# Casts of the maxima's parts as two-input operations, and eight pairs of maxima moved among the first batch's scores

## The edit

In `max_parts` the two copies that round f32 to bf16 become a maximum of the tensor with itself, with the same result. In the first layer, the eight early pairs of maxima of group 1 leave the prologue; `add_to_first` gives them places behind eight scores of batch 0, spread evenly over those ahead of `("MS", 1)` in its list, each on the two banks that rest longest around its place. Later batches keep their order.

```diff
@@ Stage.__init__
             "prologue": w + q + self.k_tiles + self.first_maxima(v, opening)
-                        + [("MS", 0), ("M", 0)] + self.maxima(1)[:self.early],
+                        + [("MS", 0), ("M", 0)] + ([] if cross else self.maxima(1)[:self.early]),
...
+        self.steady = {op: banks for op, _, banks in here}
+        if cross:
+            self.add_to_first([op + ("now",) for op in self.maxima(1)[:self.early]])
...
+    def add_to_first(self, late):
+        ops, places = self.plans["first"], {}
+        scores = [i for i, op in enumerate(ops[:ops.index(("MS", 1))]) if op[0] == "S"]
+        assert len(scores) >= len(late)
+        for n, op in enumerate(late):
+            i = scores[n * len(scores) // len(late)]
+            used = [self.steady.get(o, []) for o in ops]
+
+            def rest(k):
+                before = next((n for n in range(i + 1) if k in used[i - n]), i + 1)
+                after = next((n for n in range(len(ops) - i - 1) if k in used[i + 1 + n]), len(ops))
+                return min(before, after)
+
+            self.steady[op], self.turn[op] = sorted(range(BANKS), key=rest)[-2:], 0
+            places[i] = op
+        self.plans["first"] = [o for i, op in enumerate(ops) for o in ([op, places[i]] if i in places else [op])]
@@ max_parts
-                dve.tensor_copy(at(0), negm[:]).then_inc(m_step, 1)
+                dve.tensor_tensor(at(0), negm[:], negm[:], ALU.max).then_inc(m_step, 1)
...
-                dve.tensor_copy(at(1), mrest[:]).then_inc(m_step, 1)
+                dve.tensor_tensor(at(1), mrest[:], mrest[:], ALU.max).then_inc(m_step, 1)
```

More of the change, by code:

```diff
@@ L216, in __init__ @@
         }
+        self.steady = {op: banks for op, _, banks in here}
+        if cross:
+            self.add_to_first([op + ("now",) for op in self.maxima(1)[:self.early]])
         self.tiles = Uses(self.plans, ("S", "M", "xT", "aT", "Q", "K", "h", "gb"))
         self.jobs = Uses(self.plans, ("max", "OT", "O", "V", "lg", "W"))
-        self.steady = {op: banks for op, _, banks in here}
         self.banks, self.freed = {}, {}
+    def add_to_first(self, late):
[12 more added lines that the diff above has]
+        self.plans["first"] = [o for i, op in enumerate(ops) for o in ([op, places[i]] if i in places else [op])]
     def first_maxima(self, v, opening):
@@ L782, in job @@
                 if kind == "max":
-                    _, g, hp, qt, c = op
+                    g, hp, qt, c = op[1:5]
                     if cross and isinstance(b, int) and b == 0 and g == 0:
```

## The program it belongs to

```python
x = x + tanh(g_xattn) * xattn(layernorm(x), ctx_1024)     # keys: 1601 rows of context
x = x + tanh(g_ffn) * expert(layernorm(x))                # keys: the 512 tokens themselves
# in each:
q = proj_heads(query, Wq, bq) * (1.0 / math.sqrt(D))
k = proj_heads(key, Wk, bk);  v = proj_heads(value, Wv, bv)
scores = einsum('bhqd,bhkd->bhqk', q, k)
attn = softmax(scores, axis=-1)
out = einsum('bhqk,bhkd->bhqd', attn, v)
```

## The kernel as it stood

| | us |
|---|---|
| the profiled execution's own time | 3886.02 |
| span of its trace | 3884.3 |
| PE busy | 3735.7 (96%) |
| DVE busy | 3223.5 (83%) |
| ACT busy | 2796.4 (72%) |
| chain that ended last | PE 90%, DVE 6%, ACT 2%, issue 1%; of DVE, cross_mxp L1160 3%, mparts L1199 1% |
| DVE cast L1199, x128, ns min/median/max | 203/207/1758 |
| DVE subtraction L1201, x128, ns | 184/186/626 |
| DVE cast L1203, x128, ns | 203/208/951 |
| DVE subtraction L1205, x128, ns | 229/234/676 |
| cross_mxp L1160, 128x512, ns mean | 664 |

### Its profile

The page is one execution under the profiler, slowest core; times in us unless marked ns, Lnnn a source line. Parts: engine busy times, 40 slices in busy tenths (PEclk is TensorE's granted clock), DMA queues, the critical chain, the costliest instruction groups (busy, mean ns, idle before and its releaser), DMA issues.

```text
span 3884.3 us, 93403 instructions
## 1 busy us (share of the span) xinstructions
PE 3735.7 (96%) x27456; PEld 1407.7 (36%) x27456; DVE 3223.5 (83%) x6136; ACT 2796.4 (72%) x5155; POOL 1028.8 (26%) x1408
## 2 busy tenths in 40 slices
PE   5999999999999999999999999998899999999998
PEld 2333333333333333333333333332234343444442
DVE  7888888888888888888888888887478888888885
ACT  1777777777777777777777777766567777777776
POOL 3312213131221312122131221301134443434340
PEclk7999999999999999999999999999899999999999
DMA  6343343433333343342434333340234343433331
GB/s 190 88 105 89 95 102 93 111 101 102 94 93 86 102 118 91 95 102 84 109 98 109 86 97 91 95 108 12 69 102 129 110 133 108 129 114 126 117 118 51
DMA packets 279939, 393.49 MB, mean 101 GB/s; under 512 B 50194, under 2 KB 202002, under 8 KB 279570
## 3 DMA queue, kind: packets, MB, share of 16 engines
q1 hardware_dynamic: 277554, 386.62, 36.4%
q10 hardware_dynamic: 2016, 2.16, 0.2%
HBM read 217.72 MB, written 170.97 MB: 100 GB/s over the span
## 4 chain that ended last, share of the span: by engine, by line
PE 90%; DVE 6%; ACT 2%; issue 1%; SPq 0%; DMA 0%; DVEq 0%; ACTq 0%; POOL 0%; POOLq 0%
PE heads L924 26%; PE bank L859 24%; PE bank L796 14%; PE bank L825 6%; PE bank L898 6%; PE bank L887 3%; PE bank L815 3%; DVE cross_mxp L1160 3%; PE bank L877 2%; PE bank L868 2%; PE bank L806 2%; PE bank L839 1%; ACT prob L992 1%; DVE expert_mxp L1160 1%; DVE mparts L1199 1%
## 5 line engine op out<-in xcount | busy, mean ns | idle before, releaser
L992 ACT ACTIVATE prob<-bank 128x512 f32<-128x512 f32 (+1 forms) x4352 | 2253.2, 607 | 718.5 <-PE bank L859 694.5
L1160 DVE TENSOR_REDUCE cross_mxp<-bank 128x1 f32<-128x512 f32 (+1 forms) x3328 | 2007.9, 664 | 350.3 <-PE bank L796 332.1
L859 PE MATMUL bank<-qst,kst 64*128 64x512 bf16 (+3 forms) x8704 | 1197.2, 380 | 29.7 <-DVE cross_mxp L1160 14.1
L924 PE MATMUL heads<-prob,vp 128*32 128x512 f32 (+1 forms) x8704 | 1133.7, 608 | 5.6 <-ACT prob L992 2.7
L796 PE MATMUL bank<-kst,qst 64*128 64x512 bf16 (+1 forms) x5120 | 792.3, 347 | 73.2 <-DVE cross_mxp L1160 47.8
L1160 DVE TENSOR_REDUCE expert_mxp<-bank 128x1 f32<-128x512 f32 x1024 | 635.7, 683 | 98.4 <-PE bank L796 91.9
L1341 POOL COPY vp<-vs 128x208 f32<-128x208 f32 (+1 forms) x512 | 131.3, 304 | 1787.3 <-DVE vs L1178 1035.4
L859 PEld LDWEIGHTS bank<-qst,kst 64*128 64x128 bf16 (+3 forms) x8704 | 369.3, 95 | 627.4 <-ACT prob L992 175.1
L796 PEld LDWEIGHTS bank<-kst,qst 64*128 64x128 bf16 x5120 | 221.9, 94 | 1004.4 <-DVE cross_mxp L1160 367.2
L924 PEld LDWEIGHTS heads<-prob,vp 128*32 128x32 f32 (+1 forms) x8704 | 189.9, 108 | 411.5 <-issue 268.5
L825 PE MATMUL bank<-wv,cT 128*128 128x256 f32 (+1 forms) x832 | 207.8, 392 | 0.0
(11 more groups left out here) (121 smaller groups left out, 2234.0 us busy)
## 6 DMA issues: line engine op xcount, KB each, us to landing
cross_k<-parts SPq DMA_DIRECT2D x276, 256.0 KB
kst<-cross_k SPq DMA_DIRECT2D x124, 400.2 KB, 6.6
cT<-in_ctxT SPq DMA_DIRECT2D x16, 1601.0 KB, 8.6
kst<-cross_k SPq DMA_DIRECT2D x128, 200.1 KB, 7.3
cross_q<-parts SPq DMA_DIRECT2D x96, 256.0 KB
expert_q<-parts SPq DMA_DIRECT2D x96, 256.0 KB
expert_k<-parts SPq DMA_DIRECT2D x96, 256.0 KB
qst<-expert_q SPq DMA_DIRECT2D x128, 128.0 KB, 2.7
```

Of the source, the lines that this page charges most:

```text
L859: mm = pe.matmul(psum[banks[e]][0:KR[kt], :], kst[r, g, hp, half, 128 * kt:128 * kt + KR[kt]], qst[r, g, hp, half, :], start=(half == 0), ...
L924: mm = pe.matmul(heads[32 * j:32 * j + 32, :], vp[g % 2][0:KR[kt], kt, VW * j:VW * j + 32], prob[s % NPROB][0:KR[kt], hp, e, :], start=(kt ...
L992: act.activation(prob[s % NPROB][0:KR[kt], hp, e, :], psum[banks[e]][0:KR[kt], :], ACT.Exp)\
L1160: dve.tensor_reduce(out, seen, AX.X, ALU.max).then_inc(ring_free, 1)
```

## Forecast, written ahead of the run

The prediction took TensorE to bound the first layer and VectorE the start of batch 0. From 3888 us it took 18 for the casts' stalls and 3 for the moved maxima, giving 3867 us, range 3849 to 3881.

## Measured

The kernel needs nearly the same time, 0.15% more.

The kernel after the change takes 3894.98 us (median of 21 runs, 3889.23 to 3900.97) against 3888.65 us before (21 runs, 3884.03 to 3893.03). The ratio is 1.0015, with a 95% interval of 1.0008 to 1.0021: slower by 6 us, where 21 us faster was forecast.

What follows compares the result with a forecast made beforehand.

Steps and rivals of the forecast that it cites:

- The new form escapes the stall at 0.2 us: Rounding of the maxima: two-input operations would not wait for GpSimd as casts do; 1.2 us per batch, times 15, 18 us.
- The casts' stalls reach TensorE, 1.2 us per first-layer batch and nothing in the second layer: Steady batches: part of the casts' delay reaches TensorE in the first layer; in the second TensorE is busy 896.7 of 900 us.
- The 2.4 us of stalls per batch: First layer, both kinds of cast: time above the median, 20 us over 1400 us, of which not all reaches TensorE.
- VectorE is the limit of batch 0's start and completes group 1's maxima near 119 us, 3 us sooner: Batch 0, first layer: the same 31 us of reductions would bound the stretch; completion near 119 instead of 122.04, 3 us gained.
- The scores can start near 88 us: Batch 0, first layer: with the early maxima moved, the first score would start near 88 us instead of 99.44.
- within 0.2%: Whole kernel: time within 0.2% of before, chance 0.14; faster by more had 0.82, slower by more 0.04.
- The other side: Rival: the form waits like the cast, moved maxima cost TensorE some 8 us in batch 0, 3896 us; no separate chance given.

## Review

### Why the prediction was wrong

- Main cause. The time rose by 6 us because the eight moved pairs of maxima took PSUM banks that their neighbours in batch 0 had just used or were about to use, so that TensorE and VectorE waited for each other; the new form of the casts gave nothing. The move alone took 3896.03 us against 3889.12 (ratio 1.0015, 1.0006 to 1.0024); the two-input roundings alone took 3887.27 against 3889.12 (0.9997, 0.9989 to 1.0006). The moved order with banks dealt anew was faster than the kernel before (0.9982, 0.9971 to 0.9992).
- "The new form escapes the stall at 0.2 us", worth 18 us: wrong, and the largest error. The two-input maximum waits for GpSimd as the cast did, in the trace 1.72 us until GpSimd's subtraction ended and 0.95 us until its cast ended, and TensorE still waited 1.77 us at that place of the batch, against 1.74. The evidence used was misread: the two-input subtractions kept 0.19 us in the kernel before because they started in GpSimd's gap of 0.18 us between two instructions, after the cast ahead of them had waited. Those that did not had 626 and 676 ns as maxima, in the table of the profile before. What the traces separate is where the inputs lie. A two-input instruction that reads a PSUM bank and an SBUF tile kept its time: the addition that makes the second layer's value weights began and ended inside a GpSimd subtraction in 15 batches, at 676 to 679 ns where its median is 678. No reduction that began during such a subtraction took more than 693 ns, where the median is 681. A cast waits although it reads one tensor. These lines of the kernel before show all three: the addition (L1186) and the reduction lie within the subtraction, which ends at 2920.55, and the cast ends at 2920.62:

```profile
2918.43 2.13 POOL L551 TENSOR_TENSOR rest<-kf,parts 128x1024 f32<-128x1024 f32 x1 [0.18 <-POOL parts L548]
2919.05 0.68 DVE L1186 TENSOR_TENSOR wv<-cT,bank 128x512 f32<-128x512 f32 x1
2919.65 0.16 DVE L1197 TENSOR_REDUCE negm<-expert_mxp 128x16 f32<-128x16 f32 x1
2919.84 0.78 DVE L1199 CAST mparts<-negm 128x16 bf16<-128x16 f32 x1
```

- "The casts' stalls reach TensorE, 1.2 us per first-layer batch and nothing in the second layer": right, and too small. With all four steps as reductions, and the second and third part of the maxima left out as zeros, the kernel took 3855.87 us against 3889.12. A first-layer batch fell by 1.87 us where 1.2 had been counted, and a second-layer batch by 0.32 us where nothing had been. The 2.4 us of stalls per batch were a little high: 9 stretched casts of each kind fell into a window of 8.4 batches, and one batch has 1.49 + 0.73 = 2.2 us.
- "VectorE is the limit of batch 0's start and completes group 1's maxima near 119 us, 3 us sooner": the bound was right and the step to it wrong. It took VectorE's 31 us of reductions as a run without gaps. Each moved pair got the two of seven PSUM banks that rest longest around its place, in a list that fixes the other jobs' banks and doesn't count pairs placed already. The longest rest there is short: the first pair stood on banks 2 and 3, two jobs behind one on bank 2 and two ahead of one on bank 3. TensorE takes its jobs in order, so its maxima jobs waited for reductions to free their banks (7.2 us in 8 waits, against 4.7 in 5 before), and VectorE in turn for TensorE: 13.4 us idle, against 7.4 in the profile before and 10.1 with the two-input roundings alone. From group 0's maxima to group 1's took 45.8 us instead of the 39.4 to 42.2 of three profiles with the old order, where 3 us less than 39.4 was forecast. With the same order and every job there on the banks that rested longest it took 35.4 us, and the kernel 3881.83 us against 3886.88 (0.9982, 0.9971 to 0.9992). The same way of dealing without the move gave 0.9998 (0.9988 to 1.0008), so it is the move and its banks together that decide.
- "The scores can start near 88 us": partly. Three pairs of maxima and a job for the queries, 3.8 us long, still stood ahead of the first score in the list. It started at 94.4, 7 us after the transposes of the maximum, where before it was 15. The head start was worth nothing while group 1's maxima came later.
- The range ended 14 us below the result. The measured 0.15% slower lies in the "within 0.2%" that had 14 chances in 100; the forecast's weight, 82 in 100, was on faster. The other side was named: the form waits like the cast, and the moved maxima make TensorE wait on their banks for some 8 us, 3896 us. That is what happened, to 1 us; the 8 us were an estimate that came out near the 6 to 7 measured. Its first half could have been read from the maxima of the two-input subtractions, its second from the banks in the order list.

### What to carry to other kernels

Before rewriting a stalled instruction, look for one of the new form that starts while the other engine is in flight; a duration read in a gap between that engine's instructions tells nothing. Of the forms in this kernel, two stayed short beside GpSimd: a reduction (over one element it does a copy's work, 0.23 us) and an instruction with one operand in PSUM; only the first was tried as a replacement. When a job is put into a tuned order, deal its neighbours' buffers again: here a bank used two jobs earlier made two engines wait for each other, and the same order on rested banks took 10.6 us less from group 0's maxima to group 1's.

### What the runs showed of the hardware

- A VectorE `tensor_tensor` of 16 elements per partition, both inputs in SBUF, took 232 ns at the median and up to 2060 ns beside GpSimd's subtractions of 1024 elements; a cast of the same size 207 and up to 1758 ns; a reduction over one element 225 and at most 231 ns. Most of the waiting ones ended 0.04 to 0.09 us past the end of GpSimd's instruction.
- A `tensor_tensor` with one input in PSUM and one in SBUF did not wait: 15 of 128x512 that ran wholly inside a GpSimd subtraction took 676 to 679 ns (median 678), and 13 of 128x256 that began inside one took 424 to 426 ns (median 424).
- One wait of 1.74 us per batch on TensorE, in one of four groups, was worth 1.87 us of the batch's period. Stalls that sum to 2.2 us of VectorE per batch (excess over the medians) thus came through to more than four fifths, on an engine that is busy for 83% of the span.
- TensorE entered the loop's first pass with 5.7 to 6.0 us of "issue" in two of nine profiles, and was idle for 1.2 us or less there in the others, in kernels that are alike in that place. With it came 10.2 us at half clock. It can make two profiles differ by more than the change does, so a difference of spans has to be split by landmarks before it is explained.
